# A four-layer graph network on one core: where the comparison numbers of the one-hot rows lie

## Chip, core and metric

One core of a Trainium2 chip runs the whole program. The metric is the device time of one execution in microseconds (us), the median of three runs. TensorE, VectorE, ScalarE, GpSimd and SyncE appear in the profile as PE (with its weight loads as PEld), DVE, ACT, POOL and SP.

## What is computed

Four message-passing layers over 12,500 nodes of 96 features and 212,500 edges, sorted by destination; after each one `x = layernorm(x + layer(x))`. Cut to the parts that matter:

```python
def layer0(x): # edge_attr: 32 features per edge
    msg = relu(x[src] + edge_attr @ We + be)
    h = x + segment_sum(msg, dst)
    return relu(batchnorm(relu(h @ W1 + b1) @ W2 + b2))
def layer1(x): # bases: 96 features per edge
    h = gelu(x @ W_pre + b_pre)
    y = x + segment_sum(h[src] * bases, dst)
    return y + gelu(gelu(y @ W1 + b1) @ W2 + b2)
def layer2(x):
    pooled = segment_sum(x[src], dst) + (1 + eps) * x
    return relu(batchnorm(relu(pooled @ W1 + b1) @ W2 + b2))
def layer3(h): # drop_mask: 96 features per edge
    e = relu(concat(h[src], h[dst]) @ Wm1 + bm1) @ Wm2 + bm2
    m = segment_sum(e * drop_mask, dst)
    return relu(concat(h, m) @ Wu1 + bu1) @ Wu2 + bu2
```

## The kernel before

**Groups.** The padded edges are cut into 416 groups of 512 (`GE`), as 128 partitions by `J` = 4. For each group of a layer, four indirect DMAs on GpSimd's queue (`gather`, L529) fetch 128 rows of the node table each into the ring buffer `gat`, by node numbers in `idx`. In layers 0 to 2 every sixteenth group has only two of these, since ScalarE copies its other 256 rows as columns out of SBUF (`copy_columns`, L835). So each of the layers 0 to 2 has 1,612 gathers, and layer 3 has 1,664.

**A group's way through the core.** DVE builds the one-hot rows of the group, `hot` (`build_hot`, L983): 128 partitions by 4 times 64 (`WIN`), by comparing the numbers 0 to 63 with `rel`, the destination relative to the group's window of 64 nodes. Both inputs are broadcast views. Then it waits for the gathered rows and makes the message:

- layer 0: `raw` = edge product in PSUM (bank 2 or 3) + gathered rows in SBUF (L1124), and ScalarE applies relu (L864);
- layer 1: `msg` = gathered rows * attributes, both in SBUF (L1128);
- layer 2: no message, the gathered rows go to PE as they are;
- layer 3: a first product out of `hotT` (L1135) and transposed rows, ScalarE, a second product, and `msg` = product in PSUM * mask in SBUF (L1143).

PE multiplies message and one-hot rows into a window sum in PSUM bank 0 or 1 (L599), and DVE adds it to the nodes (`add_window`, L994: one input in SBUF, one in PSUM), which raises `window_added`.

**What orders the work.** Each engine has one hand-written loop over laps of 16 groups (`laps`). DVE's order in a step is `build_hot(s)`, message of s (behind the wait for the gathers of s), `add_window(s - 1)`, a piece of the node work in layers 1 and 3 (`node_chunk`: sums L1049 and L1061, both inputs in SBUF; statistics; normalisation), then the next step. GpSimd issues the gathers of a group when `window_added` tells that the group eight before has been added; the next layer's gathers wait for the stored node table of the whole layer (`stored`).

**Numbers and banks.** `iota` is an SBUF tensor [128, 512] that GpSimd fills once with 0, 1, 2, ... The eight PSUM banks are shared out by the lists `MM1`, `MM2`, `TR`, `BACK` and `ROWS`, by layer. `BACK[1]` = 7 is the bank into which PE turns layer 1's normalised nodes back to features-by-nodes (L643), from which ScalarE writes them to SBUF. Before the change bank 7 is also written by layer 2's node phase (L606, the tables of layer 3) and by layer 3 (`MM2[3]` = 7). Bank 3 is used in layers 0, 2 and 3, and by nothing in layer 1.

**Preparation.** DVE's part of it is a chain of short operations (`link`, L937 to L954), each of which waits for the one before. At its end `prep_done` is raised, on which all other engines wait. GpSimd has then issued the gathers of the first eight groups already, and waits for the first window.

Of the kernel before, what the change touches and what calls it, by code (L numbers as in the profile page):

```python
# [11 lines left out]
P = 128  # L12
D = 96
DE = 32
J = 4
GE = P * J
CB = P * J
WIN = 64
# [112 lines left out]
def build(nc, a, n_nodes, n_groups):  # L131
# [10 lines left out]
    with ExitStack() as ctx:  # L142
        def sb(name, shape, dt=F32):
            return ctx.enter_context(nc.sbuf_tensor(name, shape, dt))
# [32 lines left out]
        iota = sb("iota", [P, CB])  # L177
# [42 lines left out]

        MM1, MM2, TR, BACK = [4, 4, 4, 6], [5, 5, 5, 7], [0, 6, 0, 6], [2, 7, 2, None]
        ROWS = [6, 2, 6]
        ps = [ctx.enter_context(nc.psum_tensor(f"ps{i}", [P, 512], F32)) for i in range(4)]

        pre = ctx.enter_context(nc.psum_tensor("pre", [P, 2, 512], F32))
# [363 lines left out]
        def _(pe):  # L591
# [60 lines left out]
            def rows_of_columns(l, g):  # L652
                wait_copied(l, g)
                weights, rows = (wt("Wpre", D + 1), D + 1) if l == 1 else (ident[0:D, 0:D], D)
                for j in range(COPIED):
                    mm = pe.matmul(ps[ROWS[l]][:, j * D:(j + 1) * D], cols[0:rows, j * P:(j + 1) * P], weights,
                                   start=True, stop=True)
# [124 lines left out]
        def _(act):  # L782
# [40 lines left out]
            def copy_columns(l, g):  # L823
                position = g.slot(LAP)
                if position == 0:
                    act.wait_ge(list_loaded, lap_value(g, l, 16))
                    act.wait_ge(cols_used, lap_value(g, l))
                    act.nop(nofuse=True)
                for quad in edges_copied(position, 0, ACT_QUADS):
                    _, nodes = nc.values_load_multi_w_load_instructions(  # L830
                        src_list[0:1, quad.start:quad.stop], engines=(mybir.EngineType.Activation,),
                        min_val=0, max_val=NP - 1,
                        skip_runtime_bounds_check_because="src holds node numbers, as the row gathers take them")
                    for place, node in zip(quad, nodes):
                        ins = act.activation(cols[0:D, column(place):column(place) + 1],  # L835
                                             XT[l][:, bass.ds(node, 1)], ACT.Identity)
                if position == COPY_STEPS - 1:
                    ins.then_inc(act_copied, 1)

            def write_rows(l, g):  # L840

                act.wait_ge(cols_used, lap_value(g, l, plus=2))
                act.wait_ge(window_added, g.uses(LAP).value(LAP, l * G + SLOTS))
                act.activation(gat[:, SLOTS, 0:COPIED * D], ps[ROWS[l]][:, 0:COPIED * D],
                               ACT.Gelu if l == 1 else ACT.Identity).then_inc(rows_made, 1)
# [69 lines left out]
        def _(dve):  # L915
            chain = [0]

            def link(ins):

                chain[0] += 1  # L920
                ins.then_inc(prep, 1)
                dve.wait_ge(prep, chain[0])
# [15 lines left out]
                                   dst_cols_tmp.rearrange("p (g j) -> p g j", j=J),  # L938
                                   first_bc[:, :].unsqueeze(2).to_broadcast([P, G, J]), ALU.subtract))
            link(dve.tensor_copy(first_i[:, 0:G], first_bc[0:1, :]))  # L940

            link(dve.tensor_reduce(bnv[0:1, 0:1], spans, AX.X, ALU.max))
            link(dve.tensor_scalar(bnv[0:1, 1:2], bnv[0:1, 0:1], float(WIN), None, ALU.is_ge))
# [37 lines left out]
            def build_hot(l, g):  # L981

                dve.tensor_tensor(hot[:, g.slot(4), :].rearrange("p (j w) -> p j w", j=J),  # L983
                                  iota[:, 0:WIN].unsqueeze(1).to_broadcast([P, J, WIN]),
                                  rel[:, bass.ds(g.value(J), J)].unsqueeze(2).to_broadcast([P, J, WIN]),
                                  ALU.is_equal).then_inc(hot_ready, 1)

# [115 lines left out]
            for l in range(4):  # L1103
# [8 lines left out]
                with dve.If(general == 0):  # L1112
                    for s, c, stage in laps(dve, NCH, LAP, lag):
                        if s.within(G):
                            q, b = s.slot(SLOTS), s.slot(2)
                            build_hot(l, s)
                            to = gat_slot(s, l)
                            if l < 2 and (not copied(s, l) or COPIED < J):
                                dve.wait_ge(gathered[to], gathered_value(s, l))
                            if l < 2 and copied(s, l):  # L1120
                                dve.wait_ge(rows_made, lap_value(s, l))
                            if l == 0:
                                dve.wait_ge(attr_product, s.value(1, 1))
                                dve.tensor_tensor(raw[:, b, :], ps[2 + b][:, 0:J * D], gat[:, to, :],  # L1124
                                                  ALU.add).then_inc(raw_ready, 1)
                            if l == 1:
                                dve.wait_ge(attr_loaded[q], slot_value(s, n_attr[l], 16))
                                dve.tensor_tensor(msg[:, b, :], gat[:, to, :], attr[:, q, 0:J * D],  # L1128
                                                  ALU.mult).then_inc(msg_ready, 1)
                            if l == 3:  # L1130
                                rs = s.slot(ROWSLOTS)
                                dve.wait_ge(row_loaded[rs], s.uses(ROWSLOTS).value(64, 64))

                                dve.wait_ge(pre_ready, s.value(1, SLOTS - 1))
                                dve.tensor_scalar(hotT[:, b, :], drow[:, rs, 0:GE // 2],  # L1135
                                                  first_bc[:, bass.ds(s.value(), 1)], None,
                                                  ALU.is_equal).then_inc(hotT_ready, 1)
# [130 lines left out]
```

## Time and profile before

| | us |
|---|---|
| median of 3 runs | 8522.1 |
| lowest, highest | 8513.47, 8523.73 |
| the profiled execution, its own time | 8533.22 |
| its span | 8531.3 |
| POOL busy | 6320.0 (74%) |
| PE busy, DVE busy, ACT busy | 5164.0 (61%), 2197.4 (26%), 3356.4 (39%) |

The span is that of one execution, which took 0.13% longer than the median. A gather's "busy" time is the time in which GpSimd works on that instruction, not the time until its rows have landed. The layers' gathers run from 3.5 to 2065 us, 2178 to 4253, 4276 to 6294 and 6400 to 8497; between them lie the node phases.

### The profile page before, as it was taken

Reading aid. Unit: us, or ns where it says so; the run is one execution under the profiler, and the core shown is the slowest. Engines: PE = TensorE matmul, PEld = TensorE weight load, DVE = VectorE, ACT = ScalarE, POOL = GpSimd, SP = SyncE. Lnnn points to the kernel's source line nnn. Section 1 sums busy time; section 2 is a strip of 40 time slices with the busy share of each in tenths; the row PEclk is TensorE's granted clock in tenths of the full one; section 3 lists DMA queues with packets and bytes.
Section 4 is the critical chain, followed back from the end, with each engine's and each line's share of the span. In section 5 each row is a group of like instructions: output and inputs, shape, how many; then the busy total and the mean of one; then the engine's idle time right before and its main releaser. Section 6 shows DMA issues by size and latency. Waiting matters only on the chain.

```text
span 8531.3 us, 150573 instructions
## 1 busy us (share of the span) xinstructions
PE 5164.0 (61%) x25158; PEld 4250.5 (50%) x25158; DVE 2197.4 (26%) x6706; ACT 3356.4 (39%) x21459; POOL 6320.0 (74%) x6617
## 2 busy tenths in 40 slices
PE   6777777777433333333333333333358999899888
PEld 5666666666323333333323323332347777777776
DVE  2222222223322222222211111111143333333333
ACT  4555555555444444444444444444441111111111
POOL 6777777776677777777777777777757777777776
PEclk9999999999999999999999999999995656666666
DMA  3222222221233333333211111111124444444443
GB/s 86 53 53 53 54 53 54 53 53 46 79 82 82 79 83 82 81 82 82 71 39 40 41 40 41 40 41 40 41 67 120 116 118 116 116 118 116 116 117 96
DMA packets 541671, 626.25 MB, mean 73 GB/s; under 512 B 247352, under 2 KB 423225, under 8 KB 540921
## 3 DMA queue, kind: packets, MB, share of 16 engines
q0 software_dynamic: 208000, 319.90, 17.0%
q1 hardware_dynamic: 333009, 296.71, 12.0%
q10 hardware_dynamic: 112, 4.92, 0.3%
q14 instruction: 523, 4.28, 0.2%
q8 instruction: 27, 0.44, 0.0%
HBM read 596.32 MB, written 24.58 MB: 73 GB/s over the span
## 4 chain that ended last, share of the span: by engine, by line
POOL 67%; issue 23%; PE 4%; DMA 2%; DVE 1%; POOLq 1%; ACT 1%; DVEq 0%; ACTq 0%; SPq 0%
POOL gat L529 67%; DMA gat<-tab_h,idx 1%; PE ps L606 1%; PE ps L599 1%; PE pre L682 1%; PE pre L685 0%; PE pre L606 0%; PE ps L746 0%; ACT cols L835 0%; POOLq L543 0%; DVE nrm L1022 0%; POOLq L544 0%; DVEq L989 0%; PE ps L757 0%; DVE st L1002 0%
## 5 line engine op out<-in xcount | busy, mean ns | idle before, releaser
L599 PE MATMUL ps<-hot,msg 128*96 128x64 f32 x9984 | 1770.6, 354 | 1263.9 <-DVE msg L1128 976.5
L599 PEld LDWEIGHTS ps<-hot,msg 128*96 128x96 f32 x9984 | 1624.2, 263 | 1468.1 <-issue 1108.6
L529 POOL DMA_INDIRECT gat<-tab_a,idx x1664 | 1590.8, 956 | 516.9 <-issue 514.1
L529 POOL DMA_INDIRECT gat<-tab_h,idx x1612 | 1583.9, 983 | 501.4 <-issue 477.9
L835 ACT ACTIVATE cols<-nodes_a 96x1 f32 x13312 | 1665.8, 194 | 711.1 <-issue 698.1
L529 POOL DMA_INDIRECT gat<-in_x,idx x1612 | 1553.2, 964 | 509.1 <-issue 489.9
L529 POOL DMA_INDIRECT gat<-tab_x,idx x1612 | 1527.2, 947 | 514.2 <-issue 490.7
L599 PE MATMUL ps<-hot,gat 128*96 128x64 f32 x3328 | 634.7, 372 | 1159.6 <-DMA gat<-tab_x,idx 1148.9
L599 PEld LDWEIGHTS ps<-hot,gat 128*96 128x96 f32 x3328 | 568.7, 275 | 1253.7 <-issue 1127.5
L835 ACT ACTIVATE cols<-nodes_b 96x1 f32 x6656 | 826.5, 194 | 481.7 <-issue 454.2
L867 ACT ACTIVATE hid<-pre,w 96x512 f32<-96x512 f32 x416 | 283.7, 682 | 1504.3 <-PE pre L685 1442.1
L606 PE MATMUL ps<-w,attr 33*128 33x96 f32 x3328 | 840.0, 431 | 50.8 <-issue 50.8
L606 PEld LDWEIGHTS ps<-w,attr 33*128 33x128 f32 x3328 | 740.1, 325 | 133.0 <-issue 87.2
L983 DVE TENSOR_TENSOR hot<-iota,rel 128x256 f32<-128x256 f32 x1664 | 698.2, 420 | 22.1 <-issue 16.4
L994 DVE TENSOR_TENSOR nodes_a<-nodes_a,ps 96x64 f32 x832 | 181.4, 218 | 1901.4 <-PE ps L599 1885.1
L606 PE MATMUL ps<-w,hid 97*128 97x96 f32 x3328 | 670.1, 371 | 0.0
L606 PEld LDWEIGHTS ps<-w,hid 97*128 97x128 f32 x3328 | 655.5, 291 | 3.4
L1128 DVE TENSOR_TENSOR msg<-gat,attr 128x384 f32<-128x384 f32 x416 | 238.2, 572 | 1309.7 <-DMA gat<-tab_h,idx 1309.7
L682 PE MATMUL pre<-hotT,bwin 64*96 64x256 f32 x1664 | 421.2, 597 | 188.9 <-DMA gat<-tab_a,idx 157.8
L1143 DVE TENSOR_TENSOR msg<-ps,attr 128x384 f32<-128x384 f32 x416 | 231.7, 557 | 1111.3 <-PE ps L606 1091.6
L1124 DVE TENSOR_TENSOR raw<-ps,gat 128x384 f32<-128x384 f32 x416 | 231.8, 557 | 1006.8 <-DMA gat<-in_x,idx 826.6
L864 ACT ACTIVATE msg<-raw 128x384 f32<-128x384 f32 x416 | 215.7, 519 | 504.6 <-DVE raw L1124 446.8
(119 smaller groups left out, 3164.6 us busy)
## 6 DMA issues: line engine op xcount, KB each, us to landing
attr<-in_attr SPq DMA_DIRECT2D x832, 192.0 KB
drow<-in_dst_rows SPq DMA_DIRECT2D x832, 64.0 KB
attr<-in_attr0T SPq DMA_DIRECT2D x416, 64.0 KB
gat<-tab_a,idx POOLq DMA_INDIRECT x1664
gat<-in_x,idx POOLq DMA_INDIRECT x1612
gat<-tab_h,idx POOLq DMA_INDIRECT x1612
gat<-tab_x,idx POOLq DMA_INDIRECT x1612
bwin<-tab_b SPq DMA_DIRECT2D x832, 24.0 KB
```

Of the source, the lines that this page charges most:

```text
L529: pool.indirect_dma_start(out=gat[:, to, j * D:(j + 1) * D], out_offset=None, in_=table, in_offset=bass.IndirectOffsetOnAxis(ap=idx[:, ind ...
L599: mm = pe.matmul(ps[b][0:D, 0:WIN], lhs[:, j * D:(j + 1) * D], hot[:, g.slot(4), j * WIN:(j + 1) * WIN], start=(j == 0), stop=(j == J - 1))
L606: mm = pe.matmul(ps[bank][:, j * D:(j + 1) * D], lhs[:, j * P:(j + 1) * P], weights, start=True, stop=True)
L682: pe.matmul(pre[0:D, h, 0:GE // 2], bwin[half, rs, :], hotT[half, b, :], start=True, stop=False)
L835: ins = act.activation(cols[0:D, column(place):column(place) + 1], XT[l][:, bass.ds(node, 1)], ACT.Identity)
L864: act.activation(msg[:, b, :], raw[:, b, :], ACT.Relu).then_inc(msg_ready, 1)
L867: act.activation(hid[0:D, b, :].rearrange("d (h e) -> d h e", h=2), pre[0:D, :, 0:GE // 2], ACT.Relu, bias=wt("bm1")).then_inc(hid_ready, 1)
L983: dve.tensor_tensor(hot[:, g.slot(4), :].rearrange("p (j w) -> p j w", j=J), iota[:, 0:WIN].unsqueeze(1).to_broadcast([P, J, WIN]), rel[:, ...
L994: dve.tensor_tensor(window, window, ps[g.slot(2)][0:D, 0:WIN], ALU.add).then_inc(window_added, 1)
L1124: dve.tensor_tensor(raw[:, b, :], ps[2 + b][:, 0:J * D], gat[:, to, :], ALU.add).then_inc(raw_ready, 1)
L1128: dve.tensor_tensor(msg[:, b, :], gat[:, to, :], attr[:, q, 0:J * D], ALU.mult).then_inc(msg_ready, 1)
L1143: dve.tensor_tensor(msg[:, b, :], ps[2 + b][:, 0:J * D], attr[:, q, 0:J * D], ALU.mult).then_inc(msg_ready, 1)
```

## The change

The numbers 0 to 63 are copied once, in the preparation, from SBUF into the first 64 columns of PSUM bank 7 by a DVE `tensor_copy`, a new link of the chain. In layers 0 to 2, `build_hot` reads its first input from there and no longer from `iota` in SBUF; its second input, `rel`, stays in SBUF. Layer 3 reads `iota` in SBUF as before. So that bank 7 stays untouched until the last one-hot rows of layer 2 are built, `BACK[1]` is bank 3. No instruction but the copy is added, none is removed, and no wait and no order changes.

```diff
@@ -220,8 +220,10 @@
-        MM1, MM2, TR, BACK = [4, 4, 4, 6], [5, 5, 5, 7], [0, 6, 0, 6], [2, 7, 2, None]
+        MM1, MM2, TR, BACK = [4, 4, 4, 6], [5, 5, 5, 7], [0, 6, 0, 6], [2, 3, 2, None]
         ROWS = [6, 2, 6]
+
+        NUMBERS = 7
         ps = [ctx.enter_context(nc.psum_tensor(f"ps{i}", [P, 512], F32)) for i in range(4)]
@@ -938,6 +940,7 @@
             link(dve.tensor_copy(first_i[:, 0:G], first_bc[0:1, :]))
+            link(dve.tensor_copy(ps[NUMBERS][:, 0:WIN], iota[:, 0:WIN]))
@@ -981,7 +984,7 @@
                 dve.tensor_tensor(hot[:, g.slot(4), :].rearrange("p (j w) -> p j w", j=J),
-                                  iota[:, 0:WIN].unsqueeze(1).to_broadcast([P, J, WIN]),
+                                  (ps[NUMBERS] if l < 3 else iota)[:, 0:WIN].unsqueeze(1).to_broadcast([P, J, WIN]),
                                   rel[:, bass.ds(g.value(J), J)].unsqueeze(2).to_broadcast([P, J, WIN]),
                                   ALU.is_equal).then_inc(hot_ready, 1)
```

## Rows read from the trace of the kernel before

**Rows 1.** The page: busy time of each engine, and the chain that ended last.

```profile
PE 5164.0 (61%) x25158; PEld 4250.5 (50%) x25158; DVE 2197.4 (26%) x6706; ACT 3356.4 (39%) x21459; POOL 6320.0 (74%) x6617
...
POOL 67%; issue 23%; PE 4%; DMA 2%; DVE 1%; POOLq 1%; ACT 1%; DVEq 0%; ACTq 0%; SPq 0%
```

**Rows 2.** Layer 1's stretch: length, busy PE, PEld, DVE, ACT, POOL; clock; DMA share, GB/s.

```profile
2177.70:4252.70 2075.00, 770.70 (x3705) 636.72 (x3706) 583.19 (x1707) 976.93 (x6848) 1583.88 (x1612) 1.00 0.31 81
```

**Rows 3.** Gathers of layers 1, 0, 2: busy us, mean ns of one | idle before, releasers.

```profile
L529 POOL DMA_INDIRECT gat<-tab_h,idx x1612 | 1583.9, 983 | 501.4 <-issue 477.9 <-DVE nodes_b L994 13.1 <-DMA idx<-in_src_cols 10.4
L529 POOL DMA_INDIRECT gat<-in_x,idx x1612 | 1553.2, 964 | 509.1 <-issue 489.9 <-DVE nodes_b L994 19.2
L529 POOL DMA_INDIRECT gat<-tab_x,idx x1612 | 1527.2, 947 | 514.2 <-issue 490.7 <-DMA idx<-in_src_cols 23.2 <-DVE nodes_a L994 0.3
```

**Rows 4.** Line 529: ns min/median/max of layer 0's gathers.

```profile
L529 POOL DMA_INDIRECT gat<-in_x,idx x1612: 940/944/1196, 3.5 to 2064.2; - x180
```

**Rows 5.** Waits of POOL: us in total, times, longest us.

```profile
POOL gat L529 <- DVE nodes_b L994: 32.3, 49, 17.7
```

**Rows 6.** Timeline of layer 0: start us, us, engine line, what, [idle before].

```profile
1002.03 0.42 DVE L983 TENSOR_TENSOR hot<-iota,rel 128x256 f32<-128x256 f32 x1
1002.13 1.14 POOL L529 DMA_INDIRECT gat<-in_x,idx  x1 [0.30 <-issue]
...
1006.00 0.56 DVE L1124 TENSOR_TENSOR raw<-ps,gat 128x384 f32<-128x384 f32 x1 [3.54 <-DMA gat<-in_x,idx]
1006.08 0.94 POOL L529 DMA_INDIRECT gat<-in_x,idx  x1 [0.30 <-issue]
```

**Rows 7.** The same, first and last of the gathers held by `hot` in layer 0.

```profile
113.38 1.18 POOL L529 DMA_INDIRECT gat<-in_x,idx  x1 [0.30 <-issue]
...
2015.48 0.98 POOL L529 DMA_INDIRECT gat<-in_x,idx  x1 [0.30 <-issue]
```

**Rows 8.** The same for gathers that began while `raw` ran: first and last.

```profile
80.94 0.94 POOL L529 DMA_INDIRECT gat<-in_x,idx  x1 [0.30 <-issue]
...
2060.49 0.94 POOL L529 DMA_INDIRECT gat<-in_x,idx  x1 [0.30 <-issue]
```

**Rows 9.** Timeline of layer 1: a gather held by `hot`, and the last such one.

```profile
2205.62 0.41 DVE L983 TENSOR_TENSOR hot<-iota,rel 128x256 f32<-128x256 f32 x1
2205.66 1.20 POOL L529 DMA_INDIRECT gat<-tab_h,idx  x1 [0.30 <-issue]
...
4247.37 1.11 POOL L529 DMA_INDIRECT gat<-tab_h,idx  x1 [0.30 <-issue]
```

**Rows 10.** Timeline of layer 1: gathers beside `msg`, one held, one not.

```profile
2198.99 0.56 DVE L1128 TENSOR_TENSOR msg<-gat,attr 128x384 f32<-128x384 f32 x1 [3.24 <-DMA gat<-tab_h,idx]
2199.04 1.32 POOL L529 DMA_INDIRECT gat<-tab_h,idx  x1 [0.30 <-issue]
...
2220.17 0.61 DVE L1128 TENSOR_TENSOR msg<-gat,attr 128x384 f32<-128x384 f32 x1 [3.84 <-DMA gat<-tab_h,idx]
2220.20 0.94 POOL L529 DMA_INDIRECT gat<-tab_h,idx  x1 [0.30 <-issue]
```

**Rows 11.** Timeline of layer 2: first and last of the gathers held by `hot`.

```profile
4341.56 0.98 POOL L529 DMA_INDIRECT gat<-tab_x,idx  x1 [0.30 <-DVE nodes_a L994]
...
6281.81 1.01 POOL L529 DMA_INDIRECT gat<-tab_x,idx  x1 [0.30 <-issue]
```

**Rows 12.** Three DVE lines: ns min/median/max.

```profile
L983 DVE TENSOR_TENSOR hot<-iota,rel x1664: 401/417/494, 56.6 to 8498.8; 128x256 f32<-128x256 f32 x185
...
L1124 DVE TENSOR_TENSOR raw<-ps,gat x416: 549/557/559, 57.0 to 2070.5; 128x384 f32<-128x384 f32 x139
...
L1128 DVE TENSOR_TENSOR msg<-gat,attr x416: 557/559/632, 2184.9 to 4255.2; 128x384 f32<-128x384 f32 x139
```

**Rows 13.** Timeline of the preparation: two links of DVE's chain.

```profile
47.88 0.50 DVE L951 TENSOR_SCALAR first_bc<-first_bc,part,fold 128x416 f32<-128x416 f32 x1
48.41 0.15 DVE L954 TENSOR_SCALAR bnv<-w 96x1 f32<-96x1 f32 x1
```

## The prediction

> **What bounds the kernel now.** I read the page first. GpSimd is busy for 74% of the span, and the chain that ended last is 67% GpSimd and 23% "issue" [rows 1]: the gathers, one behind the other, with a fixed pause before each. The groups of line 529 show the same: in layer 0 1553.2 us of busy time and 489.9 us of "issue" idle for 1,612 gathers, 304 ns before each [rows 3]. In the list of waits GpSimd waits 49 times for a window that DVE adds, 32.3 us in all, of which 17.7 us are one wait, at the start; the other 48 come to 0.30 us each, which is the usual pause [rows 5]. So inside a layer GpSimd waits for nobody, and a gather that gets shorter by x ns shortens the program by x ns.
>
> Next, the length of a gather. Its median is 944 ns and its minimum 940 [rows 4], but the mean is 964 ns in layer 0, 983 in layer 1 and 947 in layer 2 [rows 3]. Over 944 ns each (1,612 times 0.944 is 1521.7 us) the layers spend 31.5, 62.2 and 5.5 us. That **excess** is what this change could take away.
>
> The timeline shows where it comes from. At 1002.13 a gather begins 0.10 us into a `hot` build and takes 1.14 us; at 1006.08 one begins 0.08 us into `raw` and takes 0.94 [rows 6]. `hot` has both inputs in SBUF, `raw` has one in PSUM. I took all gathers of the layers and looked up the DVE operation beside each start. Layer 0: 247 gathers are long and end 0.82 us after the end of a `hot` (that is, what is lost is the rest of `hot` at the gather's start, less 127 ns); they hold 31.5 us together, the first at 113.38, the last at 2015.48 [rows 7]. 157 gathers began inside `raw` with over 127 ns of it left, and none lost more than 9 ns (first and last in [rows 8]). The operation must also have run for some 55 ns before the gather begins: in layer 1 one `msg` (both inputs in SBUF) that starts 50 to 60 ns ahead holds its gather to 1.32 us, and one 30 ns ahead does not, and becomes 0.61 us long itself [rows 10]. So this is a contest of DVE and GpSimd over SBUF, for operations with two SBUF inputs only; the other cases with one input in PSUM, window sums (L994) and layer 3's message (L1143), held none either in my count.
>
> **The change, part by part.**
>
> - *`hot` from PSUM, 1,248 builds.* They now have the operand kinds of `raw`: first input PSUM, second SBUF. I take it that they hold no gather. Gains, each between zero (if they still hold) and the layer's whole excess: layer 0 31.5 us of 31.5 [rows 3, 7]; layer 1 141 gathers held by `hot`, together 24.3 us of 62.2 (first and last in [rows 9]); layer 2 38 gathers, 4.3 us of 5.5 (first and last in [rows 11]). I take the counted values: **60.1 us**. The rest of layer 1 stays: `msg` holds 87 gathers for 30.3 us, and the sums of the node work 30 gathers for 7.8 us.
> - *Does a hold by `msg` take the place of one by `hot`?* A message starts when its group's last gather lands, by my count 1.56 us (median) after that gather's end, beside the next group's second gather. The next `hot` follows 1.0 to 1.3 us later, beside the third. If the third is shorter, the fourth, its landing and the next `msg` all come sooner by the same time, and the distance between a `msg` and the gather beside it stays. I price this at 0, with 15 us either way for the range (half of `msg`'s 30.3).
> - *How long a `hot` takes.* No row shows this comparison from PSUM. The nearest are `raw` (one input PSUM) at 557 ns and `msg` (both SBUF) at 559 ns for the same 384 columns [rows 12]; I take 417 ns as before, between 10 less and 10 more. It lies beside GpSimd: DVE is busy for 583 of 2075 us in the fullest of these layers [rows 2], and stands idle 3.2 to 3.8 us per group before the message [rows 10]. Cost 0, up to some 3 us more per group.
> - The Trainium skill says otherwise: "VectorE: DVE Perf Modes", in the section on the TRN2 errata, gives a fixed part of 58 cycles for an operation from SBUF and 120 from PSUM, and its rules for kernel authors advise to copy PSUM data to SBUF where it is read often. By that, as an estimate, each of the 1,248 builds would be 65 ns longer, 81 us of DVE time, and even then the sum would stay, as that time lies beside the gathers; the rows of `raw` and `msg` do not agree with it.
> - *The copy.* One more link before `prep_done`. The links from 47.88 and from 48.41 take 0.50 us for 416 columns and 0.15 us for one; with the step to the next, 64 columns come to 0.18 to 0.53 us [rows 13]. It is on the path (GpSimd waits 17.7 us for the first window [rows 5]). I take +0.2 us.
> - *Bank 3 for bank 7 in layer 1.* The same transposes and the same reads, under the same waits, and no other work of layer 1 is in bank 3. Cost 0; were a wait to appear there, ScalarE (977 of 2075 us [rows 2]) has room for it.
> - *Layer 3.* Unchanged: its `hot` goes on holding gathers. 0.
>
> **Sum.** 60.1 less 0.2 is 59.9 us: the profiled execution would take 8533.2 less 60, 8473. That execution is 11 us above the median of the runs; against the median 8522.1 the forecast is **8462 us**, 0.70% less.
>
> **The rivals.**
>
> 1. *`msg` eats part of layer 1's gain.* For it: the edge lies in the densest part. In layer 1 144 gathers began between 50 ns after and 25 ns before the start of a `msg`, so a small shift turns many from free to held, at 30.3 us over 87, 0.348 us each. Against it: the argument above on landings. Some 70 more held gathers cost 24 us: 8486 us.
> 2. *`hot` goes on holding,* because one SBUF input (`rel`, broadcast) is enough for this form, or the contest is over its output. Then nothing changes: 8522 us. Against it: `raw` has an SBUF input and an SBUF output and holds nothing [rows 6, 8]. For it: `raw`'s inputs are not broadcast.
> 3. *Slower: `msg` takes nearly all.* 303 of layer 1's 390 full groups have no gather held by `msg` now. If landings come some 100 ns sooner against the gathers, all of them meet it: 303 times 0.348 is 105 us, less 60 gives +45: 8567 us. It decides from 173 further held gathers (60 over 0.348). Against it: nothing in the change touches how long a landing takes; and 144 is short of 173 even for a shift of 75 ns.
>
> The Trainium skill ("SBUF — State Buffer", on the two sides of the memory) states that VectorE operations with two SBUF inputs and GpSimd share a pair of ports, and that whoever comes first keeps it for the whole instruction. The first half agrees with [rows 6]. The second, taken of GpSimd, does not: no `hot` exceeds 494 ns [rows 12], though a gather runs for 944.
>
> **How the numbers follow.** Forecast 0.78; rival 1 0.12; rival 2 0.06; rival 3 0.03; something else 0.01. The range runs from 8438 (15 us less held by `msg`, and 9 us as the lowest run lies below the median) to 8498 (rival 1 and 12 us more for the scatter of runs and a smaller share of `hot`). A measurement of this kernel can tell about 0.2%, 17 us. Faster by more than that, below 8505: the forecast, rival 1 and the rest, 0.92. Within it: most of rival 2, 0.05. Slower: 0.03.
>
> **What would show it.** In the profile after: mean of layer 0's gathers 944 to 946 ns and their busy time near 1522 us; layer 1's mean near 968, busy near 1560; layer 2's near 945; layer 3's as before. `hot` from PSUM about 417 ns. No gather beside a `hot` of layers 0 to 2 over 960 ns. "Issue" before a gather still 304 ns. If layer 0's mean stays at 964, rival 2 holds and the main step is wrong. If layer 0's falls and layer 1's stays above 975, it is rival 1; above 1000, rival 3. If the gathers shrink and the time does not, then GpSimd's stream was not the path, and a wait longer than 0.3 us must stand before gathers.

## The result and the profile after

The changed kernel takes **8454.3 us** (median of 4 runs, 8448.56 to 8459.14) against 8520.9 (8513.47 to 8523.73, 4 runs): ratio 0.9923, 95% interval 0.991 to 0.9935, or 66.5 us less. The profiled execution took 8448.6 us with a span of 8446.7, 6 us below its median, where the one of before was 12 above its own.

The page after: busy time by engine, and the chain that ended last; then the four groups of line 531 (529 before), the gathers.

```profile
PE 5163.1 (61%) x25158; PEld 4252.6 (50%) x25158; DVE 2197.4 (26%) x6707; ACT 3355.7 (40%) x21459; POOL 6243.6 (74%) x6617
...
POOL 67%; issue 23%; PE 4%; DMA 2%; DVE 1%; POOLq 1%; DVEq 1%; ACT 0%; ACTq 0%; SPq 0%
...
L531 POOL DMA_INDIRECT gat<-tab_a,idx x1664 | 1592.6, 957 | 516.7 <-issue 513.4
...
L531 POOL DMA_INDIRECT gat<-tab_h,idx x1612 | 1537.3, 954 | 501.2 <-issue 472.8
L531 POOL DMA_INDIRECT gat<-tab_x,idx x1612 | 1524.4, 946 | 514.4 <-issue 490.8
L531 POOL DMA_INDIRECT gat<-in_x,idx x1612 | 1524.3, 946 | 506.6 <-issue 490.2
```

Against [rows 1], GpSimd's busy time fell from 6320.0 to 6243.6 us, and no other engine's changed by more than 2.1 us. Against [rows 3], layer 0's gathers went from 964 to 946 ns each, layer 1's from 983 to 954, layer 2's from 947 to 946; the pause before them stayed (490.2 us over 1,612 is 304 ns); layer 3's are as before. GpSimd's idle time of 17.7 us for the first window [rows 5] became 15.5, and the other 62 waits of that line are the usual pause of 0.30 us:

```profile
POOL gat L531 <- DVE nodes_b L997: 34.4, 63, 15.5
```

Line 986 (983 before), the build of the one-hot rows, and the copy in the preparation: ns min/median/max in the first two rows, start us and length us in the third.

```profile
L986 DVE TENSOR_TENSOR hot<-ps,rel x1248: 401/417/426, 56.1 to 6209.6; 128x256 f32<-128x256 f32 x179
L986 DVE TENSOR_TENSOR hot<-iota,rel x416: 406/418/497, 6325.8 to 8417.8; 128x256 f32<-128x256 f32 x139
```

```profile
44.50 0.23 DVE L943 COPY ps<-iota 128x64 f32<-128x64 f32 x1
44.76 0.57 DVE L945 TENSOR_REDUCE bnv<-buf_a 1x1 f32<-1x416 f32 x1
```

The build has the same median from either memory, 417 ns as in [rows 12]. Only its longest differ, 426 against 494 and 497: from PSUM, no build beside a gather is stretched as those were. The copy takes 0.26 us to the next link.

What was held before, and no longer is, in the timeline of layers 0 and 1 (start us, length us):

```profile
112.75 0.42 DVE L986 TENSOR_TENSOR hot<-ps,rel 128x256 f32<-128x256 f32 x1
112.83 0.95 POOL L531 DMA_INDIRECT gat<-in_x,idx  x1 [0.30 <-issue]
...
2168.86 0.42 DVE L986 TENSOR_TENSOR hot<-ps,rel 128x256 f32<-128x256 f32 x1
2168.97 0.94 POOL L531 DMA_INDIRECT gat<-tab_h,idx  x1 [0.30 <-issue]
```

The first gather begins 0.08 us into a `hot` and takes 0.95 us, where the one of [rows 6] at 0.10 us took 1.14. Over the layers 0 to 2, 306 gathers began at least 55 ns into a `hot` with over 127 ns of it left, and the longest of them took 952 ns. In layer 1, though, the gathers held by `msg` had become fewer too, in this one execution: from 87 gathers and 30.3 us to 27 gathers and 5.3 us. The prediction had said that these stay, so this is what most of the experiments are about. The profiled spans differ by 84.6 us, the medians by 66.5: `msg`'s 25 us are in the former, and 5 us of the last stretch behind the gathers (34.1 against 28.9 us), where TensorE's granted clock was 0.60 in the one and 0.70 in the other. With the 60.1 us of `hot` that is 90; some 5 us went the other way, to holds by the node sums (7.8 to 9.4 us in layer 1), one gather of the preparation held to 2.49 us, and layer 3's gathers (1.8 us).

### The profile page after: what moved, and what is told of

The parts are those of the page before. It is cut to its first block, busy times and chain, and to the rows that moved or that the text cites. A ratio compares the mean times of both kernels' runs of the same rounds, so it can differ in the third digit from the quotient of the medians.

```text
span 8446.7 us, 150574 instructions
## 1 busy us (share of the span) xinstructions
PE 5163.1 (61%) x25158; PEld 4252.6 (50%) x25158; DVE 2197.4 (26%) x6707; ACT 3355.7 (40%) x21459; POOL 6243.6 (74%) x6617
## 4 chain that ended last, share of the span: by engine, by line
POOL 67%; issue 23%; PE 4%; DMA 2%; DVE 1%; POOLq 1%; DVEq 1%; ACT 0%; ACTq 0%; SPq 0%
POOL gat L531 67%; DMA gat<-tab_h,idx 2%; PE ps L608 1%; PE ps L601 0%; PE pre L608 0%; PE ps L748 0%; PE pre L684 0%; PE pre L687 0%; DVEq L992 0%; POOLq L545 0%; DVE nrm L1025 0%; POOLq L546 0%; DVE st L1005 0%; PE ps L759 0%; ACT cols L837 0%
## 5 line engine op out<-in xcount | busy, mean ns | idle before, releaser
L531 POOL DMA_INDIRECT gat<-tab_h,idx x1612 | 1537.3, 954 | 501.2 <-issue 472.8
L531 POOL DMA_INDIRECT gat<-in_x,idx x1612 | 1524.3, 946 | 506.6 <-issue 490.2
L986 DVE TENSOR_TENSOR hot<-ps,rel 128x256 f32<-128x256 f32 x1248 | 520.9, 417 | 20.7 <-issue 15.3
```

Source lines behind the costliest of these rows:

```text
L531: pool.indirect_dma_start(out=gat[:, to, j * D:(j + 1) * D], out_offset=None, in_=table, in_offset=bass.IndirectOffsetOnAxis(ap=idx[:, ind ...
```

## Experiments

Every comparison is with the kernel before on the same chip. "Held by `msg`" is counted as the prediction counted it: gathers over 956 ns that end 0.82 us behind the end of that operation. The **landing** is the time from the end of a full group's last gather to the start of its message in layer 1. The twelve kernels ran in three sets of four, each set on a chip of its own, with one profile of each kernel; so what differs between the sets may be the chip or something else that a set has to itself.

### One part at a time (first set)

The bank and the copy alone:

```diff
-                                  (ps[NUMBERS] if l < 3 else iota)[:, 0:WIN]...
+                                  iota[:, 0:WIN]...
```

> Only the copy and layer 1's other bank; every one-hot build reads its numbers from SBUF as before. Theory (GpSimd's gathers are held by DVE operations with two SBUF inputs): within 5 us of the kernel before, since the copy costs 0.2 us and the bank nothing. Layer 0's gathers mean 964 ns, 247 or so held by hot. Rival (the bank or the placement of code brought part of the gain): 10 us or more faster. This run also shows whether the time from a gather's end to its landing differs from one execution to the next with the same stream of gathers: it was at least 1.43 to 1.44 us (1st percentile) in the profile before and some 0.06 us more in the profile after, in layers 1 and 2 and partly 3 alike. If that belongs to the execution, msg may hold anything from 27 to 87 gathers of layer 1 here; if it comes from the freed gathers, it holds about 87 here.

8518.8 us against 8519.2, ratio 1.0 (0.9991 to 1.0009). The copy and bank 3 for bank 7 cost nothing that can be measured.

Layer 0, 1 or 2 alone: the condition `l < 3` becomes `l == 0`, `l == 1` or `l == 2`.

> The build reads PSUM in layer 0 alone. Theory: 31 us faster than before (the excess of layer 0's gathers over 944 ns was 31.5 us), layer 0's gather mean falls from 964 to 945 or 946 ns, layers 1 to 3 keep their holds by hot (141, 38 and 86 gathers before). Rival (the gain lies in how the layers follow each other): less than 15 us or over 50.

> The build reads PSUM in layer 1 alone. Theory of the prediction (distance between a message and the gather beside it is not moved): 24 us faster, msg still holds about as many gathers as in the run with the bank alone on this chip. Rival a (freed gathers move the landings, so msg holds fewer): 45 to 50 us faster, msg holds about 27 gathers here and about 87 in the run with the bank alone. Rival b (the fall of msg's holds from 87 to 27 came from this execution's landings, not from the change): msg's count here is near that of the bank alone, whatever it is.

> The build reads PSUM in layer 2 alone. Theory: 4 us faster (38 gathers held for 4.3 us), no more than the scatter of runs; layer 2's gather mean 945 to 946 ns, other layers as before. Rival: 10 us or more, if hot in layer 2 costs in a way that the gathers' durations don't show.

| from PSUM in | us | less | ratio (95%) | held by `msg`: gathers, us |
|---|---|---|---|---|
| none | 8518.8 | 0.4 | 1.0 (0.9991 to 1.0009) | 33, 11.1 |
| layer 0 | 8486.4 | 32.8 | 0.9963 (0.9949 to 0.9976) | 25, 9.0 |
| layer 1 | 8490.7 | 28.4 | 0.9965 (0.9953 to 0.9977) | 41, 9.9 |
| layer 2 | 8516.6 | 2.5 | 0.9998 (0.9989 to 1.0007) | 27, 9.0 |

"Less" is against 8519.15, the kernel before in this set. The three layers come to 63.7 us; the whole change measured 66.5. Layer 2's share is below what this can tell. The gathers of layers 1 and 0, with the bank alone, then in layer 0's and in layer 1's kernel (busy us, mean ns):

```profile
L531 POOL DMA_INDIRECT gat<-tab_h,idx x1612 | 1570.1, 974 | 501.5 <-issue 471.2 <-DVE nodes_b L997 19.8 <-DMA idx<-in_src_cols 10.4
L531 POOL DMA_INDIRECT gat<-in_x,idx x1612 | 1559.1, 967 | 509.3 <-issue 489.7 <-DVE nodes_b L997 19.5
```

```profile
L531 POOL DMA_INDIRECT gat<-tab_h,idx x1612 | 1569.7, 974 | 501.4 <-issue 471.8 <-DVE nodes_b L997 19.2 <-DMA idx<-in_src_cols 10.4
...
L531 POOL DMA_INDIRECT gat<-in_x,idx x1612 | 1521.2, 944 | 509.1 <-issue 490.4 <-DVE nodes_b L997 18.7
```

```profile
L531 POOL DMA_INDIRECT gat<-in_x,idx x1612 | 1557.6, 966 | 509.3 <-issue 489.7 <-DVE nodes_b L997 19.7
L531 POOL DMA_INDIRECT gat<-tab_h,idx x1612 | 1540.2, 955 | 501.4 <-issue 472.4 <-DVE nodes_b L997 18.6 <-DMA idx<-in_src_cols 10.4
```

Each layer's gathers get short where that layer reads PSUM and nowhere else: layer 0's 1559.1 to 1521.2 us, layer 1's 1570.1 to 1540.2. And `msg` held 25 to 41 gathers in all four, freed or not. With the bank alone, where no `hot` was freed, it was 33 and not 87, so a fall of this size comes without any freed `hot`. What goes with it is the landing: its median in these four was 1.61 to 1.63 us, its first percentile 1.47 to 1.49; before, 1.56 and 1.43; after, 1.66 and 1.50. With the bank alone `hot` itself held gathers for 70 us in layers 0 to 2 (36.6, 28.7 and 5.3), against 60.1 in the profile before; the parts that were measured come to 64.

### Does DVE's time count, or where its operands lie? (second set)

In layers 0 to 2 each build is made twice, the first into a spare buffer of four slots; once from SBUF on top of the kernel before, once from PSUM on top of the changed one:

```diff
+                if l < 3:
+                    dve.tensor_tensor(spare[:, g.slot(4), :].rearrange("p (j w) -> p j w", j=J),
...
+                                      ALU.is_equal)
                 dve.tensor_tensor(hot[:, g.slot(4), :].rearrange("p (j w) -> p j w", j=J),
```

> The kernel before, and in layers 0 to 2 each one-hot build is made twice from SBUF, the first into a spare buffer. Theory: the pair occupies SBUF for about 0.34 us longer (one build starts about 0.34 us after the one ahead), so each held gather loses that much more, and gathers that began just behind the old build are held too, above all in layer 2. By the starts counted before: layer 0 about 120 us of holds (31.5 before), layer 1 about 87 (24), layer 2 about 55 (4): some 190 to 200 us slower than before, 8700 to 8730 us. Rival (what counts is DVE's time, not where the operands lie): the same change in this run and in the one with both builds from PSUM.

> The changed kernel, and in layers 0 to 2 each build is made twice from PSUM, the first into a spare buffer: 1248 more DVE operations of 0.42 us, 520 us of DVE time. Theory: no gather is held and the added time lies beside the gathers, so the time stays at that of the changed kernel, 8454 us, within 10 us; gathers of layers 0 to 2 mean 944 to 955 ns. Rival (DVE's time is on the path in part): 20 us or more slower than the changed kernel.

From PSUM: 8453.0 us (ratio to before 0.9918, 0.9901 to 0.9935), with 521 us more of DVE work. The changed kernel itself did not run in this set; it took 8454.3 us, 0.9923 of its own before. From SBUF: 8594.7 (ratio 1.0085, 1.0068 to 1.0101), 71 us slower than before. The same added work costs nothing that shows from one memory and 71 us from the other, which settles the question; but the size, 190 to 200 us, was a clear miss. The timeline of the doubled SBUF build in layer 0 shows why:

```profile
1009.08 0.42 DVE L985 TENSOR_TENSOR spare<-iota,rel 128x256 f32<-128x256 f32 x1
1009.26 1.06 POOL L530 DMA_INDIRECT gat<-in_x,idx  x1 [0.30 <-issue]
...
1009.42 0.42 DVE L989 TENSOR_TENSOR hot<-iota,rel 128x256 f32<-128x256 f32 x1
```

The gather ends at 1010.32, 0.82 us behind the end of the **first** build (1009.50), not of the second (1009.84). In layer 0, 235 gathers were held by the first build for 33.0 us, only 11 by the second, for 3.4: there a waiting gather gets in between the two builds. What the second build did is catch other gathers, those that begin a little later: 226 in layer 2 for 35.9 us, where 38 were held before. Against the kernel with the bank alone (the first set; the kernel before has no profile in this one) the gathers' busy time is 1.4 us more in layer 0 (1560.5), 30.0 in layer 1 (1600.1) and 37.3 in layer 2 (1565.5), 69 us in all, close to the 71 of the time.

Layer 1 is not as simple. 206 of its gathers end 0.82 us behind a first build (48.4 us) and 74 behind a second (20.1 us). 24 of the 206 began inside a node sum, and were held to the end of the build behind it, as here, where the sum ends at 2494.49, the first build at 2494.82, and the gather at 2495.64:

```profile
2493.80 0.69 DVE L1067 TENSOR_TENSOR buf_a<-buf_a,buf_b 96x512 f32<-96x512 f32 x1
2493.87 1.77 POOL L530 DMA_INDIRECT gat<-tab_h,idx  x1 [0.30 <-DVE nodes_b L1000]
2494.41 0.41 DVE L985 TENSOR_TENSOR spare<-iota,rel 128x256 f32<-128x256 f32 x1
2494.74 0.42 DVE L989 TENSOR_TENSOR hot<-iota,rel 128x256 f32<-128x256 f32 x1
```

So a hold can run over two operations, and why it ends behind the first in one place and behind the second in another is open.

### Moving the message (second set)

To see whether holds by `msg` cost what the prediction's slower rival put on them, two kernels delay it in layer 1, with copies out of PSUM that hold nothing:

```diff
                                 dve.wait_ge(attr_loaded[q], slot_value(s, n_attr[l], 16))
+                                dve.tensor_copy(spare[:, s.slot(4):s.slot(4) + 1], ps[NUMBERS][:, 0:1])
```

> The changed kernel, and in layer 1 a one-column copy from PSUM stands between the landing of the gathered rows and the message, which so starts 0.06 to 0.15 us later. Theory (msg holds only the gathers that begin 0.055 to 0.43 us behind its start, and the group's next gather but one begins at about the time of the landing): msg holds no gather beside the landing any more; 27 to 41 holds of 5 to 11 us vanish, and a few at the third gather may come: 3 to 10 us faster than the changed kernel, 8444 to 8451 us, though DVE does more work and the message comes later. Rival (a later message costs time): slower than the changed kernel.

and, in the other, instead of it

```diff
+                                for k in range(2):
+                                    dve.tensor_copy(spare[:, s.slot(4), k, :].rearrange("p (j w) -> p j w", w=WIN),
+                                                    ps[NUMBERS][:, 0:WIN].unsqueeze(1).to_broadcast([P, 6, WIN]))
```

> The changed kernel, and in layer 1 two copies of 384 columns from PSUM stand between the landing and the message, which so starts about 0.9 to 1.0 us later, 0.1 to 0.3 us ahead of the third gather in most groups. This tries the price of the prediction's slower rival. Theory: about 200 to 280 of layer 1's gathers are held by msg, for 0.2 us on average: 40 to 60 us more than in the changed kernel, 8494 to 8514 us, all of it in layer 1's gathers, whose mean rises from 954 to 980 or 990 ns. Rival (holds by msg are not what costs): time as in the changed kernel, since DVE has the room; or the time rises but not the gathers' durations, if a later window is what costs.

By 0.08 us: 8445.4 us (ratio to before 0.9908, 0.9892 to 0.9925), 8 us less than the doubled PSUM build of the same set (8453.0); `msg` still held 25 gathers, but for 3.0 us. The intervals of the two overlap, so the 8 us are no more than likely here. By 0.94 us: 8489.7 (0.9957, 0.9941 to 0.9974), 37 us more than that kernel. A piece of its layer 1, and the groups of layers 1 and 0:

```profile
3001.18 0.55 DVE L1135 TENSOR_TENSOR msg<-gat,attr 128x384 f32<-128x384 f32 x1
3001.38 1.17 POOL L532 DMA_INDIRECT gat<-tab_h,idx  x1 [0.30 <-issue]
```

```profile
L532 POOL DMA_INDIRECT gat<-tab_h,idx x1612 | 1575.3, 977 | 501.2 <-issue 490.8 <-DMA idx<-in_src_cols 10.4
...
L532 POOL DMA_INDIRECT gat<-in_x,idx x1612 | 1522.1, 944 | 509.3 <-issue 490.2 <-DVE nodes_b L998 19.1
```

265 gathers held for 52.7 us in layer 1 (977 ns a gather, against 953 in the doubled PSUM build), none more in layer 0, and no new wait before them. So holds by `msg` do cost what they last: 37 us more time for 39 us more of gathers in layer 1 (1536.6 to 1575.3).

### More layers, the other order, and the changed kernel again (third set)

Layer 3 too; its second update product shares bank 6, so that bank 7 is free:

```diff
-        MM1, MM2, TR, BACK = [4, 4, 4, 6], [5, 5, 5, 7], [0, 6, 0, 6], [2, 3, 2, None]
+        MM1, MM2, TR, BACK = [4, 4, 4, 6], [5, 5, 5, 6], [0, 6, 0, 6], [2, 3, 2, None]
...
+                    dve.wait_ge(tab_ready, 2 * NCH + PRIME)
+                    link(dve.tensor_copy(ps[NUMBERS][:, 0:WIN], iota[:, 0:WIN]))
```

> The changed kernel, and layer 3 reads the numbers from PSUM too: its second update product shares bank 6 with the first and the turned nodes, so that bank 7 is free, and the numbers are copied into it once more before layer 3. Theory: the holds by hot in layer 3 (83 to 91 gathers, 16 to 17.4 us in the profiles so far, about half of it chained to the node sum's hold) vanish: 12 to 17 us faster than the changed kernel again run on this chip, layer 3's gather mean falls from 956 or 957 to 946 to 949 ns. Rival (layer 3 is bound by TensorE at its lower clock in part): under 5 us though the gathers get shorter, and gaps before them grow.

The same with the one-column copy in layer 1:

> All four layers from PSUM, and in layer 1 the one-column copy ahead of the message. Theory: the gains add up, 18 to 25 us faster than the changed kernel, about 8430 us. Rival (the late message's 8 us were scatter): as with the four layers alone.

The changed kernel with `rel` first and the numbers second:

> The changed kernel with the two inputs of the comparison in the other order in all layers: rel from SBUF first, the numbers from PSUM second (in layer 3 both from SBUF). Theory (it is the second SBUF input that meets GpSimd, wherever the PSUM one stands, as with the window sums): within 8 us of the changed kernel, no gather held by hot in layers 0 to 2, build 0.42 us. Rival (only a PSUM first input frees the gathers): as slow as the kernel before, holds by hot as there.

The changed kernel unchanged:

> The changed kernel once more, on the chip of this call, as the measure for the other three and for the question of msg's holds. Theory: 60 to 70 us faster than before; msg's holds in layer 1 follow this execution's landings: with the shortest landings near 1.49 us, 25 to 41 gathers; with 1.44 us, 60 to 90.

| kernel | us | ratio to before (8542.1) | held by `msg` in layer 1: gathers, us |
|---|---|---|---|
| changed | 8484.6 | 0.9931 (0.9918 to 0.9945) | 138, 47.0 |
| inputs swapped | 8480.6 | 0.9926 (0.9911 to 0.9942) | 131, 44.9 |
| four layers | 8472.2 | 0.9918 (0.9904 to 0.9931) | 131, 45.4 |
| four layers, message late | 8436.2 | 0.9878 (0.9863 to 0.9893) | 32, 7.5 |

The landings of this set are shorter (median 1.54 to 1.55 us, first percentile 1.43, in all three kernels that allow the count), and the changed kernel, which had 27 holds by `msg` in its first profile, has 138 here, more than the 60 to 90 that I expected. The kernel before also had a first percentile of 1.43, with 87 holds; but 72 of its 390 landings were under 1.495 us, where the three kernels here had 105 to 113, the four of the first set 6 to 14, and the profile after 4. The holds rise and fall with that number, whether `hot` reads SBUF or PSUM. Both kernels are slower on this chip, the one before by 21 us and the changed one by 30. Layer 1 in the changed kernel here, and in the doubled PSUM build on the chip of the second set:

```profile
2969.95 0.94 POOL L531 DMA_INDIRECT gat<-tab_h,idx  x1 [0.30 <-issue]
...
2972.36 0.56 DVE L1131 TENSOR_TENSOR msg<-gat,attr 128x384 f32<-128x384 f32 x1 [3.01 <-DMA gat<-tab_h,idx]
2972.45 1.28 POOL L531 DMA_INDIRECT gat<-tab_h,idx  x1 [0.30 <-issue]
```

```profile
2954.38 0.94 POOL L532 DMA_INDIRECT gat<-tab_h,idx  x1 [0.30 <-issue]
...
2956.88 0.94 POOL L532 DMA_INDIRECT gat<-tab_h,idx  x1 [0.30 <-issue]
2956.88 0.58 DVE L1137 TENSOR_TENSOR msg<-gat,attr 128x384 f32<-128x384 f32 x1 [3.06 <-DMA gat<-tab_h,idx]
```

The same group of layer 1 in both. In the third set the message starts 2.41 us behind the start of the group's last gather, 0.09 us ahead of the next gather but one, and holds it to 1.28 us. In the second it starts at 2.50 us, with the gather, and holds nothing. A tenth of a microsecond in the landing decides over a third of a microsecond of GpSimd.

The one-column copy moves the message past that point: 8472.2 to 8436.2, 36 us, with layer 1's gathers going from 977 to 954 ns. The fourth layer gives 12 us (8484.6 to 8472.2, with no run of the one among those of the other; its gathers 955 to 948 ns). The gathers of layers 3 and 1 with both:

```profile
L532 POOL DMA_INDIRECT gat<-tab_a,idx x1664 | 1577.9, 948 | 517.0 <-issue 514.5 <-PE pre L688 2.4
L532 POOL DMA_INDIRECT gat<-tab_h,idx x1612 | 1538.0, 954 | 501.3 <-issue 471.1 <-DVE nodes_b L998 19.8 <-DMA idx<-in_src_cols 10.4
```

That kernel is 48 us faster than the changed one and 106 us (1.2%) faster than before on this chip, the fastest of the study. Swapping the inputs changes the time by no more than the runs scatter:

```profile
L531 POOL DMA_INDIRECT gat<-in_x,idx x1612 | 1521.2, 944 | 508.7 <-issue 490.4 <-DVE nodes_b L997 18.3
...
L986 DVE TENSOR_TENSOR hot<-rel,ps x1248: 397/412/422, 56.3 to 6244.0; 128x256 f32<-128x256 f32 x179
```

No gather of layers 0 to 2 was held by it, so for this operation it is the number of SBUF inputs that counts, wherever the PSUM one stands.

## Why the prediction was right, and where it was not

- **The bound and the path** were as stated: a microsecond less on the gathers is one less in the time. Layer 0 alone gave 32.8 us for 37.9 less in its gathers' busy time, layer 1 alone 28.4 for 29.9; each within its interval.
- **`hot` from PSUM holds no gather.** So it was: none, in every profile, in the layers that read PSUM. The gain of 60.1 us was sized from one profile. Measured by parts it is 63.7, together 66.5 in the result and 57.5 in the last set. The holds by `hot` themselves vary from profile to profile: layer 0's were 31.5 us in the one before and 36.6 in that with the bank alone. With a size that moves by 10 us between profiles, that 59.9 came so near the measured gain is in part luck.
- **Three readings of the trace** were too simple, and none changes the sum. The 55 ns that an operation must have run for hold for a `hot` behind a window sum, and for `msg`; but in layer 1 of the kernel before, 22 gathers that began only 12 to 23 ns into a `hot` right behind the normalisation (`nrm`) lost 265 to 277 ns each, the rest of that `hot` less 127 ns:

```profile
2507.53 0.41 DVE L983 TENSOR_TENSOR hot<-iota,rel 128x256 f32<-128x256 f32 x1
2507.54 1.22 POOL L529 DMA_INDIRECT gat<-tab_h,idx  x1 [0.31 <-issue]
```

Beside `raw` one gather, at 740.43 us, lost 17 ns and not 9 at most. And in layer 3 `hotT` holds gathers too (42 for 3.1 us, in the profile before): it is a `tensor_scalar` with one tensor and a number for each partition in SBUF, so "two SBUF inputs" has to count that number, if it is the same contest; no run here tests it.

- **The build's length** did not change, 417 ns from either memory. The estimate from the Trainium skill's table ("VectorE: DVE Perf Modes", the section on the TRN2 errata), 65 ns more per build, is not what these rows show; and the doubled build showed that even 417 ns more per group would have cost nothing.
- **The copy**: +0.2 us taken, 0.26 us measured. **The bank**: 0 taken, 0 within 0.1% measured. **Layer 3**: as said.
- **"The distance between a `msg` and the gather beside it stays"**: true of the change, as the four kernels of the first set show. But the number put on it, 87 holds and 30.3 us as a property of the kernel, failed. It goes with the landings: 87, 27, 25 to 41 and 131 to 138 holds, as these differ from set to set. So the test that the prediction named for layer 1, a mean near 968 ns, missed (954); the step that is off is the 15 us either way, which were 25 less in the profiled pair.
- **Rivals.** The first (part of layer 1's gain is eaten) did not show in the first set, where `msg` held 25 to 41 gathers with `hot` freed or not. With landings as short as in the last set it is not tested, as no kernel with `hot` from SBUF was profiled there. Against it: 16.7 us more of holds than the 30.3 before would have left 43 us of the 60, and 57.5 were measured. The second (still holding) is refuted by layer 0 alone. The third (slower, landings 100 ns sooner) did not happen; moving the message to meet the gathers cost 37 us, so holds by `msg` can use up more than half of the gain. For all of it 173 further holds were needed at 0.348 us; this try had 265 in all, of 0.199.
- The Trainium skill ("SBUF — State Buffer", on the two sides of the memory) says that VectorE operations with two SBUF inputs and GpSimd operations that read SBUF share a pair of ports, and that whoever comes first gets it for the whole instruction. That one PSUM input frees the gathers, in either place, agrees. So does a hold to the end of the DVE instruction that runs, in most cases ([rows 6]: a gather held to 1.14 us). That a gather keeps DVE out for its whole length does not agree, in the later profiles either: the longest build beside one took 497 ns, a gather 944.

## What to carry to other kernels

Where GpSimd's DMA instructions are the chain, look at how their mean stands to their median, and at what DVE runs where the long ones begin: here 2% of a gather's mean was a hold, and moving one constant operand to PSUM took it away with no work removed. Count by operation, price each hold from its own start, and ask which of the distances are fixed by the program and which by a DMA's landing, since the latter differed between the three sets here, and with it a few tenths of a per cent of the time. A small operation that shifts a two-input one past the start of a gather can be worth more than it costs.

## What the runs showed of the hardware that I had not expected

- The time from a gather's end to its landing differed between the sets by some 0.05 us (first percentile 1.43 us in the third set, 1.47 to 1.49 in the first two, alike in all kernels of a set that allow the count). The profiled executions of the changed kernel took 8448.6 and 8489.7 us, 41 us apart, and `msg`'s holds in them 5.3 and 47.0 us. That the chips differ is the nearest account, and is not shown: each set had one chip. On which chips the first two profiles were taken is not known.
- A gather that waits for DVE gets in behind the build that runs, in layer 0 of the doubled build, even where the next one is ready 0.08 us before: 235 against 11. In layer 1 it was 206 against 74, and 24 gathers were held over a sum and the build behind it.
- TensorE's granted clock averaged 0.66 in the profile of the doubled SBUF build and in that of the late message, and 0.90 to 0.91 in the other profiles; the late message's execution at 0.66 took 8442.8 us, among 8438.1 to 8449.8 for that kernel, and one of the changed kernel at 0.66 took 8452.7, among 8448.6 to 8459.1. Where gathers are the chain, that clock did not show in the time.
